# FFN weight signs transposed on TensorE instead of taken from a transposed host copy, and smaller later rounds of a count, in a graph, attention and FFN layer

## The edit

The transposed host copy, the product on GpSimd, the transposition of the inverse scales and their broadcast rows go. The weights come in as they lie, in three buffers; ScalarE scales and rounds them in four passes of 128x128, each with a column of inverse scales, takes the sign into a bf16 tile, TensorE turns that tile by four products with a bf16 identity into a PSUM bank, and ScalarE copies the bank to the tile that is stored. The tiles keep their stages: 17 before the message loop, 16 in its first eight steps. Apart from that, later rounds of a count take two chunks, one at a time, in place of four in pairs; the first four chunks of a window are as before.

```diff
+MORE = 2
 LOOP_W = 3
-FIELD = 14
+FIRST_BITS = 8
+MORE_BITS = 7
+FIELD = FIRST_BITS + MORE_BITS
...
+        raw_f = at("raw_f", [P, 3, KC, P], F32, C0)
         tb_w = at("tb_w", [P, 2, 2, KC, P], BF16, C0)
         tb_d = at("tb_d", [P, 2, KC, P], BF16, C0 + 4096)
-        t_out = at("t_out", [P, 2, KC, P], BF16, C1)
-        rinvT = at("rinvT", [P, 2, P], F32, C1)
+        t_nat = at("t_nat", [P, 2, KC, P], BF16, C1)
+        t_out = at("t_out", [P, 2, KC, P], BF16, C1 + 2048)
...
-        MIX_UNITS = NT - MIX_FIRST
-        P_UNITS = 11
+        MIX_SLOTS = [0] * MIX_FIRST + [1, 1, 1, 1, 2, 2]
+        MIX_UNITS = sum(MIX_SLOTS)
+        P_UNITS = NT - 1
         LOOP_UNITS = MIX_UNITS + P_UNITS
+        FREE_BANK = 3
+
+        def weight_bank(u):
+            return T_BANK + u % 2 if u < LOOP_UNITS - 1 else FREE_BANK
+
+        def mix_slots(i):
+            return range(sum(MIX_SLOTS[:i]), sum(MIX_SLOTS[:i + 1]))
...
-            sp.wait_ge(rinv_copied, 2)
-            sp.dma_start(rinv_rows[0:P, :], rinvT[:, 0, :]).then_inc(rinv_out, 16)
-            sp.dma_start(rinv_rows[P:, :], rinvT[0:UNITS_W * KC - P, 1, :]).then_inc(rinv_out, 16)
-            sp.wait_ge(rinv_out, 32)
...
             def load_raw(u):
-                if u >= 2:
-                    sp.wait_ge(tq_ready, u - 1)
-                sp.dma_start(raw_f[:, u % 2], ffn_T[u].rearrange("p (k n) -> p k n", k=KC)).then_inc(f_in[u % 2], 16)
-                if u >= 2:
-                    sp.wait_ge(scaled_f, u - 1)
-                sp.dma_start(rinv_bc[u % 2][:, :, :], rinv_rows[KC * u:KC * (u + 1), :].partition_broadcast(P)).then_inc(rinv_in[u % 2], 16)
+                if u >= 3:
+                    sp.wait_ge(tn_ready, u - 2)
+                sp.dma_start(raw_f[:, u % 3], ffn_weight(u)).then_inc(f_in[u % 3], 16)
 
             def spill(u):
                 sp.wait_ge(tq_ready, u + 1)
                 home = t_gu[u // 2, u % 2] if u < 2 * FT else t_dn[u - 2 * FT]
                 sp.dma_start(home, t_out[:, u % 2].rearrange("p k n -> p (k n)")).then_inc(spilled[u % 2], 16)
 
-            for u in range(2):
+            for u in range(3):
                 load_raw(u)
-            for u in range(UNITS_W):
-                spill(u)
-                if u + 2 < UNITS_W:
-                    load_raw(u + 2)
+            for u in range(UNITS_W + 2):
+                if u + 3 < UNITS_W:
+                    load_raw(u + 3)
+                if u >= 2:
+                    spill(u - 2)
...
-            def scale_raw(u):
-                if u >= UNITS_W:
-                    return
-                pool.wait_ge(f_in[u % 2], 16 * (u // 2 + 1))
-                pool.wait_ge(rinv_in[u % 2], 16 * (u // 2 + 1))
-                pool.tensor_tensor(raw_f[:, u % 2], raw_f[:, u % 2], rinv_bc[u % 2][:, :, :], ALU.mult).then_inc(scaled_f, 1)
-
-            for u in range(UNITS_W):
-                scale_raw(u)
...
             def rounded(u):
-                act.wait_ge(scaled_f, u + 1)
-                act.activation(raw_f[:, u % 2], raw_f[:, u % 2], ACT.Identity, bias=round_c[:, 0:1]).then_inc(qr_ready, 1)
+                if u >= UNITS_W:
+                    return
+                act.wait_ge(f_in[u % 3], 16 * (u // 3 + 1))
+                for c in range(KC):
+                    last = act.activation(raw_f[:, u % 3, c, :], raw_f[:, u % 3, c, :], ACT.Identity,
+                                          bias=round_c[:, 0:1], scale=rinv[:, KC * u + c:KC * u + c + 1])
+                last.then_inc(qr_ready, 1)
 
             def ternary(u):
                 act.wait_ge(qr_ready, u + 1)
                 if u >= 2:
+                    act.wait_ge(ft_done, u - 1)
+                act.activation(t_nat[:, u % 2], raw_f[:, u % 3], ACT.Sign, bias=round_c[:, 1:2]).then_inc(tn_ready, 1)
+
+            def turned(u):
+                if u < 0:
+                    return
+                act.wait_ge(ft_done, u + 1)
+                if u >= 2:
                     act.wait_ge(spilled[u % 2], 16 * (u // 2))
-                act.activation(t_out[:, u % 2], raw_f[:, u % 2], ACT.Sign, bias=round_c[:, 1:2]).then_inc(tq_ready, 1)
-
-            def quantised(u):
+                act.activation(t_out[:, u % 2], ps[:, weight_bank(u), :].rearrange("p (k n) -> p k n", k=KC), ACT.Copy
+                               ).then_inc(tq_ready, 1)
+
+            def weight_slot(n):
+                turned(n - 2)
+                ternary(n)
+                rounded(n + 2)
+
+            act.wait_ge(rinv_ready, 1)
+            for u in range(2):
                 rounded(u)
-                ternary(u)
-
-            for u in range(MIX_UNITS):
-                quantised(u)
-                if u + MIX_FIRST in MIX_WINDOWS:
-                    counts_out(MIX_WINDOWS[u + MIX_FIRST])
+            for i in range(MIX_FIRST, NT):
+                for n in mix_slots(i):
+                    weight_slot(n)
+                if i in MIX_WINDOWS:
+                    counts_out(MIX_WINDOWS[i])
...
-                quantised(MIX_UNITS + i)
-            quantised(LOOP_UNITS - 1)
+                if i < P_UNITS:
+                    weight_slot(MIX_UNITS + i)
...
+                if s <= SCALED_FIRST:
+                    turned(LOOP_UNITS + 2 * s - 2)
                 if s < SCALED_FIRST:
-                    rounded(LOOP_UNITS + 2 * s)
+                    ternary(LOOP_UNITS + 2 * s)
                 for w in beside[-2:-1]:
                     counts_out(w)
                 if s >= 1:
                     norm_of(s - 1)
                 if s < SCALED_FIRST:
-                    ternary(LOOP_UNITS + 2 * s)
+                    rounded(LOOP_UNITS + 2 * s + 2)
+                if s <= SCALED_FIRST:
+                    turned(LOOP_UNITS + 2 * s - 1)
+                if s < SCALED_FIRST:
+                    ternary(LOOP_UNITS + 2 * s + 1)
                 for w in beside[-1:]:
                     counts_out(w)
                 if s >= 2:
                     normed_high_T(s - 2)
-                if s < SCALED_FIRST:
-                    rounded(LOOP_UNITS + 2 * s + 1)
                 if s >= 1:
                     std2(s - 1)
                 if s + 1 in BIASED:
                     biased_bank(s + 1)
                 if s < SCALED_FIRST:
                     scaled_messages(s)
-                    ternary(LOOP_UNITS + 2 * s + 1)
+                    rounded(LOOP_UNITS + 2 * s + 3)
...
+            def chunk_rows(w, m, c):
+                dve.tensor_scalar(lo_hot[0:UK, m, :], iota[0:UK, 0:P], edge[0:UK, 0, bass.ds(c, 1)], None, ALU.is_equal)
+                return dve.tensor_scalar(key_hot[0:UK, m, :], iota[0:UK, :], float(w * KEYS),
+                                         edge[0:UK, 1, bass.ds(c, 1)], ALU.add, ALU.is_equal)
...
-                    first = dve.snap(first_chunk(w) + RCH - turn[0] * RCH)
+                    first = dve.snap(first_chunk(w) + RCH - turn[0] * MORE)
                     with dve.Fori(turn[0], last) as r:
-                        for u in range(PAIRS):
-                            dve.wait_ge(tail_free, r * PAIRS + (u + 1))
-                            pair_rows(w, TAIL + PAIR * u, chunk_at(r * RCH + first, PAIR * u)).then_inc(tail_ready, 1)
+                        for u in range(MORE):
+                            dve.wait_ge(tail_free, r * MORE + (u + 1))
+                            chunk_rows(w, TAIL + u, chunk_at(r * MORE + first, u)).then_inc(tail_ready, 1)
...
-                        for u in range(PAIRS):
-                            pe.wait_ge(tail_ready, r * PAIRS + (u + 1))
-                            pair_counts(TAIL + PAIR * u).then_inc(tail_free, 1)
+                        for u in range(MORE):
+                            pe.wait_ge(tail_ready, r * MORE + (u + 1))
+                            add_counts(TAIL + u, 1).then_inc(tail_free, 1)
...
+            def weight_T(u):
+                if u < 0:
+                    return
+                if u == 0:
+                    pe.wait_ge(ident_set, 1)
+                pe.wait_ge(tn_ready, u + 1)
+                if u < 2:
+                    pe.wait_ge(yl_ready, NT - 1 + u)
+                elif u < LOOP_UNITS - 1:
+                    pe.wait_ge(tq_ready, u - 1)
+                else:
+                    pe.wait_ge(tq_ready, u)
+                for k in range(KC):
+                    last = pe.matmul(ps[:, weight_bank(u), k * P:(k + 1) * P], t_nat[:, u % 2, k, :], ident16[:, :],
+                                     start=True, stop=True, skip_group_check=True)
+                last.then_inc(ft_done, 1)
...
-                if s == RINV_AT:
-                    pe.wait_ge(rinv_ready, 1)
-                    pe.transpose(ps[:, RINV_BANK, 0:P], rinv[:, 0:P], ident[:, :])
-                    pe.transpose(ps[0:UNITS_W * KC - P, RINV_BANK, P:2 * P], rinv[:, P:UNITS_W * KC], ident[:, :]).then_inc(rinv_t, 1)
...
+                    for n in mix_slots(i):
+                        weight_T(n - 1)
...
```

(101 more changed lines are left out.)

## The computation

```python
def quantize_weight(w, group_size):          # per row and group of 128 columns
    wg = w.reshape(o, i // group_size, group_size)
    scale = mean(abs(wg), axis=-1, keepdims=True) + EPS
    return (clip(round(wg / scale), -1, 1) * scale).reshape(o, i)
xn = layernorm(x)
msg_sum = segment_sum(xn[src], dst); deg = segment_sum(1, dst)
h = leaky(xn @ W_self + (msg_sum / max(deg, 1)) @ W_neigh + b)
gnn = h / max(norm(h), eps)
mix = linear_attention(xn) @ w_proj + b_proj
x = x + gnn + mix
xn2 = layernorm(x)
x = x + (silu(xn2 @ Qg.T) * (xn2 @ Qu.T)) @ Qd.T      # Qg, Qu: 1408x512, Qd: 512x1408, quantised
```

## Where the time went without the edit

| | before |
|---|---|
| median of 3 runs | 516.08 us (511.57 to 517.14) |
| the profiled execution, its own time | 513.87 us |
| its span in the trace | 511.9 us |
| mean granted TensorE clock, as a share of full | 0.973 |
| TensorE matmul busy | 465.3 us (91%) |
| VectorE busy | 424.2 us (83%) |
| ScalarE busy | 282.8 us (55%) |
| GpSimd busy | 223.2 us (44%) |
| one-hot keys (line 1079), 244 chunks | 78.3 us, mean 361 ns |
| one-hot low parts (line 1075), 122 pairs of chunks | 56.7 us, mean 465 ns |
| ScalarE on one column (128x1, line 758) | 203 ns |
| TensorE, four transposes of a 128x512 f32 tile (line 1299), on the chain | 0.44 us |
| TensorE idle before line 1408 for keys of VectorE, 17 times | 12.0 us |

### Its profile

One profiled execution on the slowest core, in us unless ns is written; L12 is line 12 of the kernel. 1 busy time (PEld: TensorE's weight loads), 2 busy tenths in 40 slices (PEclk: granted clock), 3 DMA queues, 4 the chain that ended last, 5 costly groups with the idle time before them and its releaser, 6 DMA issues.

```text
span 511.9 us, 9244 instructions
## 1 busy us (share of the span) xinstructions
PE 465.3 (91%) x2618; PEld 388.8 (76%) x2618; DVE 424.2 (83%) x967; ACT 282.8 (55%) x653; POOL 223.2 (44%) x205
## 2 busy tenths in 40 slices
PE   3999999998969788879988988999999999999994
PEld 2788787798827456648777767887899999999984
DVE  5858643666894699979888889879999999999996
ACT  5386466324103234554645545437777778877772
POOL 3229202600512213323123212101799999999994
PEclk9999999999987899998999998999999999999998
DMA  8956440200323414454343333111111100010005
GB/s 307 378 186 207 123 123 2 82 7 2 102 53 121 135 47 148 130 152 147 105 115 104 104 105 107 63 61 41 42 33 31 32 24 19 22 33 10 3 2 200
DMA packets 34704, 47.44 MB, mean 93 GB/s; under 512 B 2898, under 2 KB 18294, under 8 KB 34648
## 3 DMA queue, kind: packets, MB, share of 16 engines
q1 hardware_dynamic: 34376, 46.42, 28.5%
q10 hardware_dynamic: 272, 0.36, 0.2%
HBM read 39.81 MB, written 6.95 MB: 91 GB/s over the span
## 4 chain that ended last, share of the span: by engine, by line
PE 61%; DVE 21%; issue 8%; DVEq 4%; ACT 4%; DMA 1%; SPq 0%
PE ps L1309 22%; PE ps L1562 19%; PE ps L1578 10%; DVE key_hot L1079 6%; PE ps L1408 3%; PE ps L1495 3%; DVE lo_hot L1075 3%; PE ps L1325 1%; DVEq L1075 1%; PE ps L1299 1%; DMA raw_w<-in_L_mix_w_qkv 1%; DVEq L1079 1%; DVE stats L890 1%; PE ps L1396 1%; DVE x_sb L1194 1%
## 5 line engine op out<-in xcount | busy, mean ns | idle before, releaser
L561 POOL TENSOR_TENSOR raw_f<-raw_f,rinv_bc 128x512 f32<-128x512 f32 x33 | 44.5, 1351 | 146.3 <-DMA rinv_bc<-inverse_scale_rows 146.3
L1562 PE MATMUL ps<-xnT_h,t_w 128*128 128x384 f32 (+2 forms) x264 | 94.2, 357 | 1.2 <-DVE gate_s L1237 0.9
L1562 PE MATMUL ps<-xnT_l,t_w 128*128 128x384 f32 (+2 forms) x264 | 92.8, 352 | 0.0
L1309 PE MATMUL ps<-w_h,xnT_h 128*128 128x512 f32 (+1 forms) x160 | 69.1, 432 | 14.8 <-ACT ps L750 10.0
L1079 DVE TENSOR_SCALAR key_hot<-iota,edge 125x320 f16<-125x320 f16 x244 | 78.3, 361 | 0.1
L586 POOL TENSOR_TENSOR accT<-down_s,accT 128x512 f32<-128x512 f32 (+2 forms) x62 | 68.2, 1102 | 9.9 <-ACT down_s L810 8.9
L1075 DVE TENSOR_TENSOR lo_hot<-iota,edge 125x256 f16<-125x256 f16 x122 | 56.7, 465 | 11.8 <-issue 9.7
L1309 PE MATMUL ps<-w_l,xnT_h 128*128 128x512 f32 (+1 forms) x160 | 66.1, 413 | 0.0
L1309 PE MATMUL ps<-w_h,xnT_l 128*128 128x512 f32 (+1 forms) x160 | 65.3, 408 | 0.0
L1237 DVE SCALAR_TENSOR_TENSOR gate_s<-ps,sc,gate_s 128x512 f32<-128x512 f32 (+2 forms) x99 | 63.6, 643 | 1.1 <-ACT gate_s L810 0.5
L1237 DVE SCALAR_TENSOR_TENSOR up_s<-ps,sc,up_s 128x512 f32<-128x512 f32 (+2 forms) x99 | 63.5, 641 | 0.0
(11 more groups left out here) (168 smaller groups left out, 1012.2 us busy)
## 6 DMA issues: line engine op xcount, KB each, us to landing
raw_f<-ffn_transposed SPq DMA_DIRECT2D x33, 256.0 KB, 3.0
rinv_bc<-inverse_scale_rows SPq DMA_DIRECT2D x33, 256.0 KB, 3.5
piece<-in_L_ffn_w_gate SPq DMA_DIRECT2D x11, 256.0 KB, 3.6
piece<-in_L_ffn_w_up SPq DMA_DIRECT2D x11, 256.0 KB, 3.2
piece<-in_L_ffn_w_down SPq DMA_DIRECT2D x11, 256.0 KB, 3.4
ternary_gate_up<-t_out SPq DMA_DIRECT2D x22, 128.0 KB, 1.7
tb_w<-ternary_gate_up SPq DMA_DIRECT2D x11, 256.0 KB, 2.9
raw_w<-in_L_mix_w_qkv SPq DMA_DIRECT2D x8, 256.0 KB, 5.6
```

Source lines behind the costliest of these rows:

```text
L561: pool.tensor_tensor(raw_f[:, u % 2], raw_f[:, u % 2], rinv_bc[u % 2][:, :, :], ALU.mult).then_inc(scaled_f, 1)
L1309: last = pe.matmul(out_, lhs(ql), rhs(qr), start=(n == 0 and not onto), stop=(n == 3 * len(pairs) - 1), skip_group_check=onto)
L1562: last = pe.matmul(group_rows(t, slot), t_w[:, j % 3, part, n, :], xnT[q][:, n, c0:c1], start=(q == 0), stop=(q == 1))
```

## Measured

Change in run time: +1.4%.

| | before | after |
|---|---|---|
| median | 516.61 us (511.57 to 517.79) | 523.18 us (521.37 to 523.73) |
| span of the profiled execution | 511.9 us | 521.4 us |
| VectorE busy | 424.2 us | 395.9 us |
| ScalarE busy | 282.8 us | 327.0 us |
| GpSimd busy | 223.2 us | 178.9 us |

The ratio of after to before is 1.0136, with a 95% interval of 1.0075 to 1.0198: slower by 1.4%, where some 2% faster was forecast. (Some executions of a kernel run at a lower granted TensorE clock and take longer; every ratio here leaves them out.)

What follows compares the result with a forecast made beforehand. VectorE was taken as the fullest engine in the message loop, TensorE as the next limit. 10 + 2 - 3, about 9 us less than 516, rounded to 10 for smaller gains: 506 us, range 498 to 514.

Steps and rivals of the forecast that it cites:

- the second term: Windows just above four chunks: rounds of two spare perhaps 16 chunks on VectorE, some 8 us, half off the chain; 2 us net.
- way to the other side: Message loop: ScalarE's in-order queue delays bias and scaled messages, one-chunk rounds with two buffers stall; 524 us; slower, chance 0.09.
- The first term: Message loop: removing 33 GpSimd products ends some 16 us of stretched VectorE key time, two thirds pace-setting: some 10 us saved.
- The third term: Per tile, ScalarE gains 1.2 us and TensorE four short products, about 0.4 us; together 3 us charged.
- the wait that was feared: Message loop: ScalarE already holds TensorE 1.57 us before the self product; 0.3 us a step charged there.

## Afterwards

### Why the prediction was wrong

The prediction expected some 10 us less, 506 us, from 33 GpSimd products that stretch VectorE (10 us saved), from rounds of two that make fewer chunks (2 us saved net), and against them longer work on ScalarE and TensorE (3 us). The kernel took 523.18 us against 516.61.

**The main cause.** The change also made the later rounds of a count smaller, two chunks of edges instead of four, and these cost 24.0 us: with them put back to four in pairs, and the weights still turned on TensorE, the kernel took 499.17 us. The rounds of two make 226 chunks instead of 244, about as the prediction reckoned (it said 16 fewer), but they have two slots, buffers for the one-hot rows of a later chunk, instead of four, and fill them one chunk at a time. VectorE runs ahead of TensorE to make the one-hot rows of a window, and with two slots it can make two later chunks and then stands until TensorE counts them. TensorE's next counts come after a neighbour product. A neighbour product, in turn, waits until VectorE has taken the low parts of an earlier one out of PSUM, and these stand in VectorE's order behind the rest of the window. In one step VectorE stood for 5.17 us and TensorE then for 2.27. The stage of the neighbour products took 50.7 us against 38.3 with rounds of four, and the stage ahead of it, of projection and first windows, 48.6 against 38.4.

**That it is the slots**, and not the making of single chunks, is shown for rounds of four: with two slots 560.66 us, with four 501.90, all else equal. For rounds of two it is shown in part. With four slots the neighbour stage came down from 50.7 to 42.9 us, 7.8 of the 12.4 lost there. But that kernel as a whole took 522.23 us against 523.18, as the stage ahead rose from 48.6 to 54.7 us; its slots were chosen by a register, and each turn of its counting loop took 1.63 us instead of 1.32. How the 10 us lost in the stage ahead divide is known for the first window alone, which has 24 later chunks in every kernel: 10.5 us with rounds of four in pairs, 11.3 with chunks made singly, 14.2 with two slots, and 15.6 with rounds of two in two slots. Of 5.1 us, 2.9 go with the slots, 1.4 with the doubled number of turns and 0.8 with single chunks. A turn of two chunks took 1.32 us, two of them 2.65, where a round of four in pairs took 1.6 to 2.0.

**The step that failed** is the second term, the rounds of two: put at 2 us saved, it was 24.0 us lost beside the turned weights, and some 16 when the rounds of two were put into the kernel before by themselves (some 531 us against 515.58). The prediction priced instructions (fewer chunks, more turns in one window) and not the distance by which one engine may run ahead of the other. The diff told it: the later chunks are written to TAIL + u with u below MORE, which is two slots, where they had been written in two pairs, which is four. The prediction's own way to the other side named one-chunk rounds that stall in two buffers, at 524 us together with ScalarE's queue; half of that way happened, and it was enough. That its 524 lies so near the measured time is luck: it set 20 us lost against 10 saved, where the runs gave 24.0 against 16.4.

**A second cost that the prediction did not see**, part of the 24.0 us, is the threshold for the low parts of the counts. It stayed at 8 rounds while a round was halved, and the first window, with 6 rounds before and 12 after, crossed it. Four VectorE subtractions and 20 more products came in. With the threshold at 16 the kernel took 521.08 us, some 2 us less, which is no more than the scatter of the runs leaves open.

**The first term, VectorE stretched by GpSimd's products, had the right mechanism.** With the products gone and all 244 chunks still made, VectorE was busy for 399.5 us instead of 424.2, and the keys for 62.3 instead of 78.3, the 16 us that the prediction worked out from their mean and median. It counted two thirds of that line alone as saved, but other lines were stretched too (the pairs of low one-hot parts 56.7 us before, 51.4 without GpSimd). The Trainium skill, page "SBUF — State Buffer", section "Who interferes with whom", says that VectorE and GpSimd share a pair of ports as an exclusive lock, and that a VectorE instruction in a mode that uses both of its port pairs blocks GpSimd or is blocked by it for a whole instruction. The traces agree: with products of 1.3 us on GpSimd a key took up to 1404 ns, 1.1 us over the median, and without products none took over 304. Whether the keys run in such a mode no run shows.

**The third term, the longer work on ScalarE and TensorE, was sized too large on the path, or the first too small.** Weights turned on TensorE, taken alone, gave 16.4 us (515.58 to 499.17), where the prediction's first and third terms together gave 7; no run parts the two. ScalarE does take longer for a tile, by some 1.5 us (four passes 1.64 for 0.72, and a copy of 0.58) where 1.2 was forecast. But the wait that was feared did not grow. Before the change TensorE waited 10.0 us for ScalarE's bias copy:

```profile
PE ps L1309 <- ACT ps L750: 10.0, 6, 2.5
```

After it no such wait is listed, and ScalarE's 18.8 us of waits for GpSimd's products are gone too. That the one follows from the other is likely, but no run shows it.

**Part of the loss is the clock.** After the change TensorE waited for keys in every turn of the first window's counts, and its granted clock fell to the lower of its two levels, 1.2 GHz: from 150 to 160 us it was 0.50 of full, against 0.77 with rounds of four. The projection tile behind these counts took 5.00 us and the next one, at the higher level, 2.83. The kernel before had fallen there too (0.52). In the neighbour stage it had not: its clock was 1.00 there, and 0.93 after the change (before, then after):

```profile
core 0: us, PE busy (x) PEld busy (x) DVE busy (x) ACT busy (x) POOL busy (x), PEclk, DMA share, GB/s
...
186.00:227.00 41.00, 37.11 (x199) 26.52 (x197) 37.88 (x108) 21.28 (x37) 11.30 (x8) 1.00 0.44 133
```

```profile
core 0: us, PE busy (x) PEld busy (x) DVE busy (x) ACT busy (x) POOL busy (x), PEclk, DMA share, GB/s
...
190.00:241.00 51.00, 42.53 (x227) 29.70 (x226) 31.44 (x114) 32.42 (x74) 0.00 (x0) 0.93 0.24 64
```

With rounds of four in two slots it was 0.67 from 200 to 260 us. Each fall here came where TensorE had been waiting; that the waits brought it is likely and not shown by a run of its own, and how many us it cost was not measured apart.

### What to carry to other kernels

Count in a diff not only the instructions that go but the slots between two engines: where one engine prepares work that another takes up late in its own order, too few slots can make the two run in turn, and here cutting 18 of 244 chunks did not pay for it. When a unit of work is halved, look for every threshold that is counted in that unit. A change of two parts should be priced and tried by its parts: here one gained 16.4 us and the other lost 24.0 on top of it.

### What the runs showed that was not expected

- With four slots, chosen by a register, a turn of the counting loop was 0.31 us longer than with two fixed ones (1.63 us against 1.32); in the stage where a window has 12 turns, that kernel lost 6.1 us, most of the 7.8 us that its second pair of slots gave in the neighbour stage.
- Two slots instead of four cost 58.8 us with rounds of four, though no wait of VectorE for a slot was over 6.2 us.
- Removing VectorE's waits for ScalarE (6.3 us, in the first four windows, for the low parts of the counts) left the neighbour stage as long as it was (50.8 against 50.7 us); VectorE then waited longer for its slots (28.5 us in all instead of 21.8), and the granted clock was lower there.
